# Folding the squared queries of four heads at a time instead of two

### What does this kernel compute?

```python
def _L0_xattn_ref(latents, context, Wq, Wk, Wv, Wo, q_norm_w, k_norm_w):   # latents (4, 256, 512), context (4, 64, 512)
    def rms_norm(x, w):
        var = jnp.mean(jnp.square(x), axis=-1, keepdims=True)
        return x * jax.lax.rsqrt(var + EPS) * w
    kv = jnp.concatenate([context, latents], axis=1)
    q = (latents @ Wq).reshape(bsz, q_len, 32, 128).transpose(0, 2, 1, 3)
    k = (kv @ Wk).reshape(bsz, kv_len, 8, 128).transpose(0, 2, 1, 3)
    v = (kv @ Wv).reshape(bsz, kv_len, 8, 128).transpose(0, 2, 1, 3)
    q, k = rms_norm(q, q_norm_w), rms_norm(k, k_norm_w)
    scores = jnp.einsum('bhgqd,bhkd->bhgqk', q.reshape(bsz, 8, 4, q_len, 128), k) * scale
    out = jnp.einsum('bhgqk,bhkd->bhgqd', jax.nn.softmax(scores, axis=-1), v)
    return out.transpose(...).reshape(bsz, q_len, 4096) @ Wo

x = x + jnp.tanh(g_xattn[0]) * _L0_xattn_ref(_layernorm(x), ctx_4096, ...)
x = x + jnp.tanh(g_ffn[0]) * _L0_ffn_ref(_layernorm(x), ...)
x = x + jnp.tanh(g_xattn[1]) * _L1_xattn_ref(_layernorm(x), ctx_4096, mask, ...)
x = x + jnp.tanh(g_ffn[1]) * _L1_ffn_ref(_layernorm(x), ...)
```

### What was edited?

In the first layer only, ScalarE squares each head in four quarters of 32 partitions, so that four heads fill the 128 partitions of a tile with four rows. After four slots VectorE adds the rows in two steps, behind the low part of the queries (which moves behind the biases of the second two scores), and TensorE sums four heads with a four-column matrix, after the context's projection of slots 3 and 7. ScalarE's squares move behind the third transposed tile. GpSimd has no fold, and makes the two powers of a four in one slot. To make room the tile `pctx` has one buffer instead of two, `k_raw` of the first layer goes into `k_norm`, and some constants are made or loaded later. During the fill the first four comes in two parts of two heads.

```diff
+        def ends_four(g, s):
+            return s % 4 == 3 and not at(g, s, -1, 3) and exists(g * SLOTS + s + 4, UNITS)
+        def four_fold(dve, L, g, s):
+            n = 1 if first_heads(g, s) else four_count(g, s)
+            lanes = slice(0, 64) if first_heads(g, s) else slice(64, P) if at(g, s, -1, 7) else slice(0, P)
+            dve.tensor_tensor(sq[lanes, 0:2, :], sq[lanes, 0:2, :], sq[lanes, 2:4, :], ALU.add).then_inc(L.sq_step, 1)
+            dve.wait_ge(L.sq_step, n)
+            dve.tensor_tensor(sq[lanes, 0, :], sq[lanes, 0, :], sq[lanes, 1, :], ALU.add).then_inc(L.sq_sum, 1)
+        def four_square(act, L, g, s):
+            pos = s % 4
+            if pos == 0:
+                wait(act, L.ssq_mm, 0 if filling(g) else g * 2 + s // 4 + 2)
+            for r in range(4):
+                ins = act.activation(sq[pos * 32:pos * 32 + 32, r, :], query_bank(g, s)[r * 32:r * 32 + 32, :], ACT.Square)
+            ins.then_inc(L.sq_done, 1)
+        def four_sums(pe, L, g, s, dst):
+            n = 1 if first_heads(g, s) else four_count(g, s)
+            lanes, heads = (64, 2) if first_heads(g, s) else (P, 4)
+            pe.wait_ge(L.sq_sum, n)
+            wait(pe, L.ssq_var, n - 1)
+            for i in range(4):
+                mm = pe.matmul(dst[:, 4 * i:4 * i + heads], sq[0:lanes, 0, i * P:(i + 1) * P],
+                               four_ones[0:lanes, 0:heads], start=True, stop=True)
+            mm.then_inc(L.ssq_mm, 1)
...
 GpSimd, attn_pool:
-                query_fold_pool(pool, L, g, s)
...
-                if not sums_a_slot_late(g, s):
-                    query_norm_pool(pool, L, g, s)
+                if ends_four(g, s) and not sums_a_slot_late(g, s):
+                    four_norm_pool(pool, L, g, s, [0])
... (key norms)
+                if ends_four(g, s) and not sums_a_slot_late(g, s):
+                    four_norm_pool(pool, L, g, s, [2])
...
 TensorE, attn_pe:
-                if not even and exists(k, UNITS) and not sums_a_slot_late(g, s):
-                    wait(pe, L.o_lo, g * SLOTS + (s - 1))
-                    query_sums(pe, L, g, s, o_bank[1])
                 if exists(n, NB):
... (projections of keys and values)
+                if ends_four(g, s) and not sums_a_slot_late(g, s):
+                    wait(pe, L.o_lo, g * SLOTS + (s - 1))
+                    four_sums(pe, L, g, s, o_bank[1])
...
 ScalarE, attn_act:
                     act.copy(qT[0][:, head, half * 512:half * 512 + 512], query_bank(g, s)[:, :]).then_inc(L.q_hi, 1)
-                    query_square(act, L, g, s)
+                t_high([2])
+                if exists(k, UNITS):
+                    four_square(act, L, g, s)
...
-                t_high([2])
                 exps([2, 3])
...
 VectorE, attn_dve:
                 t_low([0, 1])
+                inverse_sum(0)
+                t_low([2])
+                if exists(u, UNITS):
+                    biases([2, 3])
                 if exists(k, UNITS):
                     dve.wait_ge(L.sq_done, k + 1)
                     dve.tensor_tensor(qT[1][...], query_bank(g, s)[:, :], qT[0][...], ALU.subtract).then_inc(L.q_lo, 1)
+                    if ends_four(g, s) or first_heads(g, s):
+                        four_fold(dve, L, g, s)
+                    if ends_four(g, s):
+                        inverse_sum(1)
-                inverse_sum(0)
... (low part of the keys)
-                t_low([2])
-                if exists(u, UNITS):
-                    biases([2, 3])
... (output accumulation, second inverse sum of the other slots, low part of the values' result)
-                if not even and exists(k, UNITS) and not sums_a_slot_late(g, s):
-                    query_var(dve, L, g, s, o_bank[1][:, 0:8])
+                if ends_four(g, s) and not sums_a_slot_late(g, s):
+                    four_var(dve, L, g, s, o_bank[1][:, 0:16])
```

More of the change, by code:

```diff
@@ L65, in build @@
         ident = sb("ident", [P, P])
-        identb = sb("identb", [P, P], BF16)
         ones = sb("ones", [P, 1])
-        ones_row = sb("ones_row", [1, P])
         pair_ones = sb("pair_ones", [P, 2])
+        four_ones = sb("four_ones", [P, 4])
         mhalf = sb("mhalf", [P, 8])
@@ L97, in build, with sbs @@
         raw_o = sb("raw_o", [P, 2, 512])
-        sq = sb("sq", [P, 2, 512])
-        k_raw = sb("k_raw", [P, 3, HD])
+        with ExitStack() as over_sq:
+            def sbs(name, shape, dt=F32):
+                return over_sq.enter_context(nc.sbuf_tensor(name, shape, dt))
+            sbs("sq_pairs", [P, 2, 512])
+            k_raw = sbs("k_raw", [P, 2, HD])
+            bmask = sbs("bmask", [P, 2, CTX])
+            identb = sbs("identb", [P, P], BF16)
+            fwb = sbs("fwb", [P, DM], BF16)
+            fwm = sbs("fwm", [P, 3, DM // QBLK])
+        sq = sb("sq", [P, 4, 512])
         k_norm = sb("k_norm", [P, 3, HD])
@@ L102, in build @@
         rq = sb("rq", [P, HPG, TILES])
-        rq_var = sb("rq_var", [P, 4, 2])
+        rq_var = sb("rq_var", [P, 4, 4])
         kss = sb("kss", [P, 3])
@@ L110, in build @@
         rs = sb("rs", [P, 2, 4])
-        bmask = sb("bmask", [P, 2, CTX])
         with ExitStack() as between:
@@ L127, in build @@
             pT = [sb0(f"pT_{n}", [P, 2, 512], F32R) for n in ("hi", "lo")]
-            pctx = sb0("pctx", [P, 2, 2, 2, CTX])
+            pctx = sb0("pctx", [P, 2, 2, CTX])
             pc = sb0("pc", [P, 512], F32R)
@@ L145, in build @@
         fwa = sb("fwa", [P, DM])
-        fwb = sb("fwb", [P, DM], BF16)
-        fwm = sb("fwm", [P, 3, DM // QBLK])
         block = ctx.enter_context(nc.Block())
@@ L159, in build @@
         gate_set = sem("gate_set")
+        identb_set = sem("identb_set")
         kw_set = sem("kw_set")
@@ L216, in __init__ @@
                 self.sq_sum = s("sq_sum")
+                self.sq_step = s("sq_step")
                 self.ssq_mm = s("ssq_mm")
@@ L309, in query_pair, with four_count, first_heads @@
             return g * (SLOTS // 2) + (s + 4) // 2
+        FOURS_Q = UNITS // 4
+        def four_count(g, s):
+            return g * 2 + (s + 4) // 4 + 2
+        def ends_four(g, s):
+            return s % 4 == 3 and not at(g, s, -1, 3) and exists(g * SLOTS + s + 4, UNITS)
+        def first_heads(g, s):
+            return at(g, s, -1, 5)
+        def four_fold(dve, L, g, s):
[4 more added lines that the diff above has]
+            dve.tensor_tensor(sq[lanes, 0, :], sq[lanes, 0, :], sq[lanes, 1, :], ALU.add).then_inc(L.sq_sum, 1)
@@ new lines, in four_var @@
+        def four_var(dve, L, g, s, src):
+            n = 1 if first_heads(g, s) else four_count(g, s)
+            heads = 2 if first_heads(g, s) else 4
+            dve.wait_ge(L.ssq_mm, n)
+            wait(dve, L.rq_ready, 1 if at(g, s, -1, 7) else 0 if first_heads(g, s) else (g * 2 + (s + 4) // 4) * 2)
+            dve.tensor_scalar(rq_var[:, :, 0:heads], src.rearrange("p (t h) -> p t h", h=4)[:, :, 0:heads], 1.0 / HD,
+                              L.eps, ALU.mult, ALU.add).then_inc(L.ssq_var, 1)
@@ new lines, in four_norm_pool @@
+        def four_norm_pool(pool, L, g, s, heads):
+            n = 1 if first_heads(g, s) else four_count(g, s)
+            half = 0 if filling(g) else (s // 4 + 1) % 2
+            pool.wait_ge(L.ssq_var, n)
+            for head in heads:
+                pool.tensor_tensor(rq[:, head:head + 2, half * 4:half * 4 + 4],
+                                   rq_var[:, :, head:head + 2].rearrange("p t h -> p h t"),
+                                   mhalf[:, :].rearrange("p (h t) -> p h t", h=2), ALU.pow).then_inc(L.rq_ready, 1)
@@ L316, in query_norm_pool @@
                 pool.wait_ge(L.ssq_var, p + 1)
-                pool.tensor_tensor(rq[:, head:head + 2, half * 4:half * 4 + 4], rq_var[:, :, :].rearrange("p t h -> p h t"),
-                                   mhalf[:, :].rearrange("p (h t) -> p h t", h=2), ALU.pow).then_inc(L.rq_ready, 1)
+                pool.tensor_tensor(rq[:, head:head + 2, half * 4:half * 4 + 4],
+                                   rq_var[:, 0:2, :].rearrange("p a (b h) -> p h (a b)", h=2), mhalf[:, :].rearrange("p (h t) -> p h t", h=2), ALU.pow).then_inc(L.rq_ready, 1)
         def query_fold_pool(pool, L, g, s):
@@ L349, in query_var @@
             wait(dve, L.rq_ready, p)
-            dve.tensor_scalar(rq_var[:, :, :].rearrange("p t h -> p (t h)"), src, 1.0 / HD, L.eps, ALU.mult, ALU.add)\
+            dve.tensor_scalar(rq_var[:, 0:2, :].rearrange("p a b -> p (a b)"), src, 1.0 / HD, L.eps, ALU.mult, ALU.add)\
                 .then_inc(L.ssq_var, 1)
@@ L462, in slot @@
                 if at(g, s, -1, 6) or at(g, s, 0, 0):
-                    query_norm_pool(pool, L, *before(g, s))
-                query_fold_pool(pool, L, g, s)
+                    four_norm_pool(pool, L, *before(g, s), [0] if filling(g) else [2])
                 if exists(u, UNITS):
@@ L471, in slot @@
                             .then_inc(L.pn_ready, 1)
```

(70 more changed lines are left out.)

### What does the profiler show before the change?

One profiled execution on the slowest core, in us unless ns is written; L12 is line 12 of the kernel. 1 busy time (PEld: TensorE's weight loads), 2 busy tenths in 40 slices (PEclk: granted clock), 3 DMA queues, 4 the chain that ended last, 5 costly groups with the idle time before them and its releaser, 6 DMA issues.

```text
span 1426.2 us, 26111 instructions
## 1 busy us (share of the span) xinstructions
PE 1345.0 (94%) x7590; PEld 1146.4 (80%) x7592; DVE 971.8 (68%) x2406; ACT 858.6 (60%) x2246; POOL 866.3 (61%) x1059
## 2 busy tenths in 40 slices
PE   6899999999999999999999988899999999999954
PEld 5788888888888888888888777677888888888741
DVE  6455656565656665665665667579777777877898
ACT  3565565655565666656665652576777777677641
POOL 7575575575575664664764553457766767667452
PEclk9999999999999999999999998899999999999976
DMA  4010010010010100110110010111211111111001
GB/s 127 9 60 16 1 60 16 11 47 15 22 44 7 37 29 7 37 29 7 38 36 14 24 46 8 38 45 46 67 44 37 51 45 51 44 37 51 8 1 59
DMA packets 27877, 49.01 MB, mean 34 GB/s; under 512 B 4145, under 2 KB 4401, under 8 KB 27826
## 3 DMA queue, kind: packets, MB, share of 16 engines
q1 hardware_dynamic: 27826, 48.38, 11.1%
HBM read 46.27 MB, written 2.10 MB: 34 GB/s over the span
## 4 chain that ended last, share of the span: by engine, by line
PE 80%; DVE 12%; ACT 3%; issue 2%; POOL 2%; DMA 0%; DVEq 0%; SPq 0%; ACTq 0%; POOLq 0%
PE q_bank L301 9%; PE q_bank L303 9%; PE q_bank L302 9%; PE d_bank L301 6%; PE d_bank L303 6%; PE d_bank L302 6%; PE o_bank L301 4%; PE o_bank L303 3%; PE o_bank L302 3%; PE t_bank L530 3%; PE s_bank L1062 3%; PE s_bank L301 3%; PE s_bank L303 2%; PE s_bank L302 2%; PE o_bank L342 2%
## 5 line engine op out<-in xcount | busy, mean ns | idle before, releaser
L470 POOL TENSOR_TENSOR probs<-probs,rs 128x512 f32<-128x512 f32 x128 | 133.5, 1043 | 199.6 <-DVE rs L803 199.6
L688 ACT ACTIVATE probs<-s_bank,nb,rq 128x320 f32<-128x320 f32 x256 | 156.5, 618 | 158.8 <-DVE nb L794 158.8
L301 PE MATMUL q_bank<-xT_lo,wq_hi 128*128 128x512 f32 x480 | 196.2, 409 | 6.0 <-DVE vc_lo L904 3.9
L302 PE MATMUL q_bank<-xT_hi,wq_lo 128*128 128x512 f32 x480 | 190.8, 398 | 0.0
L303 PE MATMUL q_bank<-xT_hi,wq_hi 128*128 128x512 f32 x480 | 190.6, 397 | 0.0
L317 POOL TENSOR_TENSOR rq<-rq_var,mhalf 128x8 f32<-128x8 f32 x64 | 105.6, 1650 | 96.6 <-DVE rq_var L350 96.6
L843 DVE TENSOR_TENSOR qT_lo<-q_bank,qT_hi 128x512 fp32r<-128x512 f32 x60 | 41.5, 692 | 165.1 <-ACT sq L333 165.1
L325 POOL TENSOR_TENSOR sq<-sq 128x512 f32<-128x512 f32 x64 | 82.7, 1292 | 116.8 <-ACT sq L333 116.6
L333 ACT ACTIVATE sq<-q_bank 64x512 f32<-64x512 f32 x240 | 142.3, 593 | 9.1 <-PE t_bank L342 6.0
L790 DVE TENSOR_REDUCE nmx<-s_bank 128x1 f32<-128x320 f32 x256 | 113.1, 482 | 2.6 <-PE s_bank L303 0.6
L301 PEld LDWEIGHTS q_bank<-xT_lo,wq_hi 128*128 128x128 f32 x480 | 90.7, 189 | 29.8 <-DVE vc_lo L904 6.1
(11 more groups left out here) (349 smaller groups left out, 4224.0 us busy)
## 6 DMA issues: line engine op xcount, KB each, us to landing
raw_a<-in_wq SPq DMA_DIRECT2D x64, 256.0 KB, 2.6
raw_a<-in_wkv SPq DMA_DIRECT2D x32, 256.0 KB, 2.7
raw_o<-in_wo SPq DMA_DIRECT2D x32, 256.0 KB, 2.8
raw_o<-in_wo SPq DMA_DIRECT2D x8, 512.0 KB, 3.7
raw_a<-in_wo SPq DMA_DIRECT2D x8, 512.0 KB, 3.6
xs<-in_x SPq DMA_DIRECT2D x8, 256.0 KB, 5.3
out<-xs SPq DMA_DIRECT2D x8, 256.0 KB, 2.1
fwv<-in_fw SPq DMA_DIRECT2D x4, 256.0 KB, 2.7
```

The lines of the kernel that those rows point to most:

```text
L301: pe.matmul(dst, lhs[0], rhs[1], start=start, stop=False)
L302: pe.matmul(dst, lhs[1], rhs[0], start=False, stop=False)
L470: pool.tensor_tensor(p2[:, :, 0:256], p2[:, :, 0:256], r2.to_broadcast([P, 2, 256]), ALU.mult)\
L688: act.activation(probs[:, par, j, 0:320], s_bank[j % 2][:, 0:320], ACT.Exp, bias=nb[:, par, j:j + 1], scale=rq[:, head, tile:tile + 1], ac ...
```

### What were the times without the change?

| | |
|---|---|
| median of 3 runs | 1425.87 us |
| profiled execution, its own time | 1428.01 us |
| its span in the trace | 1426.2 us |
| TensorE matmuls busy | 1345.0 us (94%) |
| VectorE, ScalarE, GpSimd busy | 971.8, 858.6, 866.3 us |
| chain that ended last | PE 80%, DVE 12%, ACT 3% |
| mean granted TensorE clock | 0.976 |

### Did it help?

The kernel now needs 1.1% more time.

The changed kernel took 1440.81 us, the median of 4 runs (1439.88 to 1442.22), against 1425.94 us of the kernel before (1422.88 to 1426.61). The ratio is 1.0111, with a 95% interval from 1.0095 to 1.0127: 1.1% slower. The prediction was 1414 us, faster. The profiled execution has a span of 1440.4 us.

The account below looks back on a forecast made before the run. It took TensorE as the limit in the first layer's steady part, busy 586.7 of 590 us. 1425.9 - 14.5 - 1.5 + 4 + 1 gave about 1415 us; it predicted 1414 us, between 1405 and 1427 us.

Parts of the forecast that it names:

- each removed sum's 0.9 to 1.0 us of TensorE as time won: First layer: sums of two become sums of four, removing fifteen sums of 0.9 to 1.0 us, 14 to 15 us saved.
- GpSimd by its busy time: Steady part of the first layer: GpSimd has about 356 us of work in 590 us, against TensorE's 586.7 us.
- the fill and the later loads: Fill before the steady part, and constants loaded later: 1 us of cost in all.
- ScalarE's doubled squares: Four squares of some 0.59 us instead of two: 1.2 us more per slot, about 55 us on 356, staying below TensorE.
- the slot after a sum: Power of 1.65 us must be done before the next biases: 0.2 to 0.3 us wait in 15 slots, 3 to 4 us.
- The sum kept behind the context's projection: Remaining sums cover part of the time in which the projection's bank is emptied, perhaps 1 to 3 us more saved.
- The slower way that it named: Chain from fold to exponential 2 us late at 15 fours: costs 30 us, about 1441 us; slower by over 0.3%: 0.10.
- VectorE's order: VectorE no longer stands 123.7 us before the queries' low part while biases wait; exponentials no later in most slots.

### Why was the prediction wrong?

The kernel became 1.1% slower, 1440.8 us against 1425.9 us. By the starts of TensorE's query projections it was 11.05 us late when the steady part began, and lost 6.9 us more by the last of the layer's eight groups; behind it some of that came back. There are two main causes. One is four squares of ScalarE in place of two in the fill, before the steady part: put into the kernel before, in a few slots, they alone made it 12 us slower. The other is a wait of TensorE in the steady part, which undid the removed sums: without it the changed kernel took 1421.5 us.

**In the steady part: TensorE's freed time went into a wait for VectorE, which GpSimd holds up.** The prediction took each removed sum's 0.9 to 1.0 us of TensorE as time won, 14.5 us in all, and put no wait in these slots. This is the step that failed. The removed sums stood in slots 1 and 5 of the eight slots of a group, between the values and the next scores, and there they covered two short passes of VectorE on the context's values, `vc_dup` and `vc_lo`. The next query projection waits for `vc_lo` through a shared counter, though these slots' context tile doesn't use its bank. In the kernel before `vc_lo` ended 0.2 us ahead of that projection; the prediction didn't ask what the removed sums covered. From the projection of slot 1 to that of slot 2 it was 11.33 us before and 12.27 us in the changed kernel: 0.94 us lost in each such slot where 1.0 us should have been won. With that wait relaxed it was 10.34 us, and the changed kernel took 1421.5 us, 0.2% faster than before (ratio 0.9981, 0.9970 to 0.9992), instead of 1440.8 us. The same edit in the kernel before did nothing (ratio 1.0004).

The saving was also taken too large. With the wait relaxed half of it comes back as a longer next stretch, where TensorE waits up to 0.5 us for another pass of VectorE: over both stretches it was 24.8 us before, 25.8 us in the changed kernel and 24.4 us with the wait relaxed. So a removed sum of 1.0 us was worth some 0.5 us.

**That wait is two engines in each other's way.** The prediction weighed GpSimd by its busy time and by the power's place in the norms' chain, and didn't ask what would run in place of the fold and the power that the change takes from these slots. In the kernel before GpSimd was at the power while VectorE made `vc_lo`; in the changed one the split of the next weights runs there. In all 11 overlaps with the split's subtraction between 100 and 700 us `vc_lo` took 1.39 us and ended 0.14 us after the subtraction, and in all 12 overlaps with the power 0.28 us. With the split held until `vc_lo` was made, and nothing else changed, the two VectorE passes took 0.50 us instead of 2.03 us, the stretch fell by the same 1.53 us, and the kernel took 1425.7 us (ratio 0.9997). Over both stretches it took 24.3 us, as little as with the wait relaxed, so without this overlap the wait costs nothing more; the 4 us between the two medians lie, by the profiles, behind this layer, where the clock was lower.

By the Trainium skill, "Trainium Architecture — The Big Picture", § What this means for kernel authors, VectorE and GpSimd share a pair of SBUF ports under an exclusive lock rather than splitting the bandwidth, and "GPSIMD Engine Reference", § 8. Key points, names VectorE instructions with two SBUF inputs as those that contend. The trace agrees beside the split: `vc_lo` reads two SBUF tiles, and its 1.39 us end 0.14 us after GpSimd's instruction. Beside the power, which reads SBUF tiles too, it does not: the same pass took 0.28 us with the power running from before its start to behind its end. The cause by ports is an explanation that fits the split; what the runs show is that the overlap with the split costs 1.53 us.

**In the fill: four squares instead of two, and the fold, stand before TensorE.** The prediction gave the fill and the later loads 1 us together; it was 11 us, or 14 us against a profile of the kernel before's work in which the clock didn't fall in the fill. This term is the second step that failed. The prediction reckoned ScalarE's doubled squares against its room in the steady part only, and had no term for a stretch in which TensorE stands until squares, fold and low part are done. Four squares of 32 partitions take 2.4 us where two of 64 take 1.2 us. The kernel before with the four squares in the fill and four more slots, and nothing else, was 7.5 us late at the same point and took 1436.6 us (ratio 1.0085), 12 us more than the kernel before in the same round. The changed kernel with two of the four left out there came 8.0 us earlier at that point in its profile; its time, 1434.7 us (ratio 1.0089, 1.0061 to 1.0118), is lower than the changed kernel's, but the interval doesn't exclude that one's ratio. Two profiles with the same work in the fill differed by 3.0 us at that point, so these delays are rough. The folds' share is less well settled: with the first step of the fold cut short there the profile was 5.8 us earlier at that point, but the time, 1438.4 us, can't be told from the changed kernel's by its interval.

**The clock was lower in the fill too.** Between 30 and 100 us the mean granted clock was 0.85 in the changed kernel, against 0.95 before; the part below 1 is time at the lower of the two levels, 1.2 instead of 2.4 GHz. It fell after a wait of 2.87 us in the changed kernel; the eight small matmuls behind it took 1.87 us, and 1.05 us in the kernel with fewer squares, where the wait was 1.68 us. A longer wait doesn't always do it: in two profiles with the same work, TensorE fell to half clock behind a wait of 2.57 us in one and not behind 2.58 us in the other. How much of the 11 us is clock and how much is wait was not separated.

**What was feared didn't come.** The prediction set 3 to 4 us aside for the slot after a sum, where the power of the inverse norms must be done before the next biases. The stretches from slot 3 to 4 and 7 to 0 became 0.4 and 0.5 us shorter (12.90 and 12.61 us), those behind them stayed at 13.5 us. The sum kept behind the context's projection covers VectorE's context work there: 0.9 us a group, about 6 us in seven groups, where the prediction had 1 to 3 us. So with the wait relaxed a group is 1.9 us shorter than before, close to the 2 us of the prediction, but by luck: the removed sums gave about half of what it took, and the moved ones more. The slower way that it named, a norm chain 2 us late for TensorE at each four, is not what happened; that it also gave 1441 us is a coincidence. VectorE's order did free the exponentials, as foreseen: ScalarE's wait for the bias fell from 114.8 to 29.0 us in 590 us. TensorE gained nothing that shows by it.

### What carries over to other kernels?

When work is taken from the engine that sets the time, look in the timeline at what the other engines do during exactly that work: if a pass ends just before the next wait (here 0.2 us), the freed time can turn into a wait, and a counter shared by several tiles can make it a wait for something not needed. Work that leaves GpSimd lets other work of GpSimd move up, and two-input passes of VectorE beside it can stretch from 0.3 to 1.4 us; check what will overlap with what. Two profiles of the same work can differ by a stretch at half clock (here 3 us in the fill), so a delay of a few microseconds wants more than one profile. A fill must be costed by its own chain, not by the room of the steady part.

### What was not expected of the hardware?

- A VectorE subtraction of 64x128 from two SBUF tiles took 0.28 us beside GpSimd's power (128x8, 1.66 us) and 1.39 us beside GpSimd's subtraction (128x512, 1.26 us). A plain copy of 64x128 in SBUF beside the split's first pass took 0.64 us, and 0.22 us with GpSimd held. So it isn't GpSimd being busy alone that counts, but what it runs.
- ScalarE's square of 32 partitions by 512 took 589 ns, of 64 by 512 it took 593 ns.
- A kernel in which GpSimd waits for VectorE in each group spread over 1419.13 to 1432.01 us in 10 runs, the one with the relaxed wait over 1420.13 to 1425.16 us. The times go with the mean granted clock: 1419.13 to 1420.82 us at 0.976 to 0.978, 1425.14 to 1432.01 us at 0.963 to 0.970. Why the clock differs from run to run is open.
